# Three shared-expert down products behind the last routed tile of a decoder layer

**Trace summary.** How to read it: one execution, slowest core, us unless ns; L and a number is a source line. 1 busy time by engine, 2 the same in 40 slices (tenths; PEclk the granted TensorE clock), 3 DMA queues, 4 the chain that set the end, 5 groups by cost and what they waited for, 6 DMA issues and landing times.

```text
span 1583.3 us, 23811 instructions
## 1 busy us (share of the span) xinstructions
PE 1556.1 (98%) x7776; PEld 1332.6 (84%) x7777; DVE 1040.8 (66%) x2230; ACT 583.5 (37%) x997; POOL 455.2 (29%) x390
## 2 busy tenths in 40 slices
PE   7999999999999999999999999999999999999996
PEld 5888888888888888888888888888888889999995
DVE  4798877788887788787787778755663582222221
ACT  4444443434444434444344344333111322333332
POOL 3445332134223233222233221113200003332342
PEclk9999999999999999999999999999999999999998
DMA  7886764677976686985686777466631037778743
GB/s 288 280 315 221 231 220 138 236 289 263 307 278 225 249 307 242 305 302 211 247 308 248 298 295 277 138 212 194 235 100 48 7 114 217 233 194 264 220 86 40
DMA packets 106004, 351.70 MB, mean 222 GB/s; under 512 B 11248, under 2 KB 31728, under 8 KB 100400
## 3 DMA queue, kind: packets, MB, share of 16 engines
q1 hardware_dynamic: 92688, 312.63, 54.9%
q0 software_dynamic: 13216, 37.79, 10.2%
HBM read 227.18 MB, written 123.19 MB: 221 GB/s over the span
## 4 chain that ended last, share of the span: by engine, by line
PE 93%; DVE 3%; DMA 1%; POOL 1%; issue 1%; ACT 1%; POOLq 0%; SPq 0%; ACTq 0%; DVEq 0%
PE bank L366 30%; PE bank L368 30%; PE bank L367 30%; PE bank L1956 1%; PE bank L2075 1%; DMA rows<-x_rows,ids_e 0%; DMA resid<-x 0%; POOL store L669 0%; PE bank L2032 0%; DMA out<-x_early,ids_e 0%; DVE place_hot L1638 0%; DVE tile_vals L1648 0%; DVE resid L1476 0%; PE bank L1756 0%; PE bank L1755 0%
## 5 line engine op out<-in xcount | busy, mean ns | idle before, releaser
L711 POOL TENSOR_TENSOR probs<-probs,causal 128x256 f32<-128x256 f32 x126 | 90.7, 740 | 408.5 <-ACT probs L891 408.5
L368 PE MATMUL bank<-store,wqk 128*128 128x512 f32 x512 | 202.1, 395 | 0.0
L367 PE MATMUL bank<-store,wqk 128*128 128x512 f32 x512 | 201.8, 394 | 0.0
L366 PE MATMUL bank<-store,wqk 128*128 128x512 f32 x512 | 201.8, 394 | 0.0
L1284 DVE SCALAR_TENSOR_TENSOR resid<-bank,factor,resid 128x512 f32<-128x512 f32 x256 | 189.3, 741 | 1.2 <-PE bank L368 1.1
L669 POOL TENSOR_TENSOR pre_split<-pre_raw,pre_split 128x1528 fp32r<-128x1528 f32 x34 | 120.7, 3550 | 142.4 <-ACT pre_split L853 142.4
L889 ACT ACTIVATE probs<-bank 128x512 f32<-128x512 f32 x189 | 85.8, 528 | 131.2 <-PE bank L368 131.2
L368 PEld LDWEIGHTS bank<-store,wqk 128*128 128x128 f32 x512 | 96.0, 188 | 22.9
L367 PEld LDWEIGHTS bank<-store,wqk 128*128 128x128 f32 x512 | 96.0, 188 | 20.8
L366 PEld LDWEIGHTS bank<-store,wqk 128*128 128x128 f32 x512 | 96.0, 188 | 20.0 <-DMA wqk<-wqk_parts 0.2
L1315 DVE TRANSPOSE_TENSOR_REDUCE bank<-probs 128x16 f32<-128x512 f32 (+3 forms) x256 | 108.4, 492 | 0.0
(11 more groups left out here) (333 smaller groups left out, 3966.9 us busy)
## 6 DMA issues: line engine op xcount, KB each, us to landing
pre_parts<-pre_split SPq DMA_DIRECT2D x34, 1528.0 KB, 6.6
wqk<-wqk_parts SPq DMA_DIRECT2D x96, 512.0 KB, 5.0
pre_raw<-pre SPq DMA_DIRECT2D x34, 764.0 KB, 8.0
store<-wv_parts SPq DMA_DIRECT2D x12, 2048.0 KB, 9.4
wo<-wo_parts SPq DMA_DIRECT2D x48, 512.0 KB, 8.3
expert_w<-pre_parts SPq DMA_DIRECT2D x8, 2816.0 KB, 11.6
wqk_parts<-wqk SPq DMA_DIRECT2D x16, 1024.0 KB, 5.1
expert_w<-pre_parts SPq DMA_DIRECT2D x8, 1536.0 KB, 8.8
```

Of the source, the lines that this page charges most:

```text
L366: nc.tensor.matmul(out_ap, a_hi, b_hi, start=first, stop=False)
L367: nc.tensor.matmul(out_ap, a_hi, b_lo, start=False, stop=False)
L368: return nc.tensor.matmul(out_ap, a_lo, b_hi, start=False, stop=last)
L711: nc.gpsimd.tensor_tensor(diagonal, diagonal, causal[:, :, :], ALU.mult).then_inc(S["masked"], 1)
```

**Timings so far.**

| | before |
|---|---|
| time, median of 3 runs | 1586.21 us (1584.1 to 1586.29) |
| span of the profiled execution | 1583.3 us |
| PE busy | 1556.1 us, 98% |
| DVE busy | 1040.8 us, 66% |
| ACT busy | 583.5 us, 37% |
| POOL busy | 455.2 us, 29% |
| chain that ended last | PE 93%, DVE 3%, DMA 1%, POOL 1%, issue 1%, ACT 1% |

**Reference program.**

```python
x = x + attention(layernorm(x))                      # 4 x 512 tokens, width 512, 16 heads of 128
x = x + token_expert(layernorm(x), token_ids, ctx)   # one of 4 experts, chosen by token id
x = x + moe(layernorm(x))

def moe(x):                                          # 2048 tokens, width 512
    probs = softmax(x @ gate_w.T)                    # 8 experts
    weights, selected = top_k(probs, 2)
    weights = weights / (weights.sum(-1, keepdims=True) + 1e-20)
    out = silu(x @ shared_gate.T) * (x @ shared_up.T) @ shared_down.T     # inner width 704
    y = silu(x @ expert_gate[e].T) * (x @ expert_up[e].T) @ expert_down[e].T   # inner width 352, each e
    return out + sum over the 2 selected experts of weight * y
```

**Modification.**

`FULL_STEPS` goes from 6 to 3, so three fewer down products run between the up products. The order of the down products becomes `PLACES`: tiles 0 to 11, then 15, then 12, 13 and 14. The first 13 run in the shared stage as before. The last three (`LATE`) run at the end: one between the last two routed down products, two behind the last. The residual rows of these three tiles are stored to the output early, before their shared part is known, so that the scatter-adds can go on top. After the last scatter-add has landed, the three rows are loaded back from the output in one DMA, the three down products are added to them, and each is stored. The first routed expert's weights are loaded later, since three activations lie in their place for a while. The special handling of the last routed tile (split transposes in other banks) goes, and the pool's wait for stored tiles counts 14 transfers (13 tiles and the early store) in place of 16.

```diff
--- before.py
+++ after.py
@@ -38,7 +38,9 @@
 CLASSES = 3 * TOKEN_EXPERTS
 
 
-FULL_STEPS = 6
+FULL_STEPS = 3
+EARLY_FROM, LATE_FROM = 6, 12
+LATE = 3
 
 EXPERTS, TOPK, INNER = 8, 2, 352
 SHARED = 2 * INNER
@@ -142,9 +144,14 @@
         assert sb.at <= nc.sbuf_usable_end
 
 
-        early_acts = Region(raw_at)("early_acts", [P, FULL_STEPS - 1, SHARED])
+        early_acts = Region(raw_at)("early_acts", [P, LATE_FROM - 1 - EARLY_FROM, SHARED])
+        mid_acts = Region(weights_at)("mid_acts", [P, EARLY_FROM - FULL_STEPS, SHARED])
+        sb = Region(second_region + 4 * 2 * (UP + DOWN))
+        aT_hi_late = sb("aT_hi_late", [P, SC, P], F32R)
+        aT_lo_late = sb("aT_lo_late", [P, SC, P], F32R)
+        assert sb.at <= second_region + 4 * 2 * KC * SH_WIDTH
         sb = Region(first_region)
-        late_acts = sb("late_acts", [P, 3, SHARED])
+        late_acts = sb("late_acts", [P, LATE, SHARED])
         aT_hi_odd = sb("aT_hi_odd", [P, SC, P], F32R)
         aT_lo_odd = sb("aT_lo_odd", [P, SC, P], F32R)
         assert sb.at <= routing_at
...
@@ -387,21 +391,30 @@
 
             if t < FULL_STEPS or t == TILES - 1:
                 return act_sb[:, :]
-            if t < 2 * FULL_STEPS - 1:
-                return early_acts[:, t - FULL_STEPS, :]
-            if t == 2 * FULL_STEPS - 1:
+            if t < EARLY_FROM:
+                return mid_acts[:, t - FULL_STEPS, :]
+            if t < LATE_FROM - 1:
+                return early_acts[:, t - EARLY_FROM, :]
+            if t == LATE_FROM - 1:
                 return rows[:, 2:4, :].rearrange("p a d -> p (a d)")[:, 0:SHARED]
-            return late_acts[:, t - 2 * FULL_STEPS, :]
-
-        def odd(t):
-
-            return t >= FULL_STEPS and (t - FULL_STEPS) % 2
-
-        def aT_of(t):
-            return (aT_hi_odd, aT_lo_odd) if odd(t) else (aT_hi, aT_lo)
-
-        def aT_s(t, c0, c1):
-            return bank[(0 if odd(t) else AT) + c0 // KC][:, c0 % KC * P:(c0 % KC + c1 - c0) * P].rearrange("p (c n) -> p c n", n=P)
+            return late_acts[:, t - LATE_FROM, :]
+
+        PLACES = [*range(LATE_FROM), TILES - 1, *range(LATE_FROM, TILES - 1)]
+        LATE_AT = TILES - LATE
+        LATE_BANKS = (3, 0, 1)
+
+        def odd(n):
+
+            return FULL_STEPS <= n < LATE_AT and (n - FULL_STEPS) % 2
+
+        def aT_of(n):
+            if n == LATE_AT + 1:
+                return aT_hi_late, aT_lo_late
+            return (aT_hi_odd, aT_lo_odd) if odd(n) or n >= LATE_AT else (aT_hi, aT_lo)
+
+        def aT_s(n, c0, c1):
+            pair = (2, 6) if n >= LATE_AT else (0, 1) if odd(n) else (AT, AT + 1)
+            return bank[pair[c0 // KC]][:, c0 % KC * P:(c0 % KC + c1 - c0) * P].rearrange("p (c n) -> p c n", n=P)
 
         def xT_of(t):
             return (xT_odd[:, 0], xT_odd[:, 1]) if t % 2 else (xT_hi[:, :, :], xT_lo[:, :, :])
...
@@ -632,8 +645,6 @@
             for t in range(TURNED_FROM):
                 store_x3(t)
             sp.wait_ge(S["pre_stored"], 16 * PRE_JOBS)
-            sp.wait_ge(S["s_xT_ready"], 1)
-            load_expert(0)
             for t in range(TURNED_FROM, PT):
                 store_and_turn(t)
             turn_x3(PT - 1)
@@ -642,15 +653,26 @@
                 if t > PT:
                     turn_x3(t - 1)
             turn_x3(TILES - 1)
-            for t in range(TILES):
-                if t == TILES - 2:
+            late = slice(LATE_FROM, LATE_FROM + LATE)
+            sp.wait_ge(S["x_added"], LATE_FROM + LATE)
+            sp.dma_start(ov[:, late, :], resid[:, late, :]).then_inc(S["stored"], 16)
+            for n in range(LATE_AT):
+                if n == FULL_STEPS + 1:
+                    sp.wait_ge(S["s_aT_ready"], EARLY_FROM)
+                    load_expert(0)
+                if n == LATE_AT - 2:
                     sp.wait_ge(S["table_ready"], 1)
                     load_expert(1)
-                sp.wait_ge(S["s_y_out"], t + 1)
-                sp.dma_start(ov[:, t, :], resid[:, t, :]).then_inc(S["stored"], 16)
+                sp.wait_ge(S["s_y_out"], n + 1)
+                sp.dma_start(ov[:, PLACES[n], :], resid[:, PLACES[n], :]).then_inc(S["stored"], 16)
             for e in range(2, EXPERTS):
                 load_expert(e)
             sp.wait_ge(S["e_added"], 16 * ETILES)
+            sp.dma_start(resid[:, late, :], ov[:, late, :]).then_inc(S["late_loaded"], 16)
+            for n in range(LATE_AT, TILES):
+                sp.wait_ge(S["s_y_out"], n + 1)
+                sp.dma_start(ov[:, PLACES[n], :], resid[:, PLACES[n], :]).then_inc(S["late_stored"], 16)
+            sp.wait_ge(S["late_stored"], 16 * LATE)
 
         @block.gpsimd
         def _(pool):
@@ -814,7 +836,7 @@
             pool.wait_ge(S["ids_ready"], 1)
             for g in range(E_AHEAD):
                 gather(g)
-            pool.wait_ge(S["stored"], 16 * TILES)
+            pool.wait_ge(S["stored"], 16 * (LATE_AT + 1))
             for g in range(ETILES):
                 if g + E_AHEAD < ETILES:
                     gather(g + E_AHEAD)
...
@@ -1016,15 +1036,13 @@
                 nc.scalar.activation(act_sb[:, 0:INNER], bank[0][:, 0:INNER], ACT.Silu).then_inc(S["e_silu"], 1)
                 if g < ETILES - 1:
                     xT_high("e", g + 1)
-                    if g:
-                        y_copy_e(g - 1)
+                else:
+                    aT_high_s(LATE_AT)
+                if g:
+                    y_copy_e(g - 1)
                 if g == 0:
-                    act.wait_ge(S["s_y"], TILES - 1)
-                if g < ETILES - 1:
-                    aT_high("e", g)
-                else:
-                    aT_high_last("e")
-                    y_copy_e(g - 1)
+                    act.wait_ge(S["s_y"], LATE_AT - 1)
+                aT_high("e", g)
 
             def xT_high_s(t):
                 act.wait_ge(S["s_xT_ready"], t + 1)
@@ -1054,27 +1072,27 @@
                 if half == 0:
                     if 1 <= g <= FULL_STEPS:
                         act.wait_ge(S["s_aT_ready"], g)
-                    if g == FULL_STEPS:
+                    if g == EARLY_FROM:
                         act.wait_ge(S["s_xT_ready"], PT)
                         for j in range(2):
                             act.wait_ge(S[f"x3_stored{j}"], 16 * (PT // 2))
-                    if g == 2 * FULL_STEPS - 1:
+                    if g == LATE_FROM - 1:
                         for j in range(2):
                             act.wait_ge(S[f"x_y_stored{j}"], 16 * len(range(j, XTILES, 2)))
-                    if g == 2 * FULL_STEPS:
+                    if g == LATE_FROM:
                         act.wait_ge(S["s_xT_ready"], TILES - 3)
                         for j in range(2):
                             act.wait_ge(S[f"x3_stored{j}"], 16 * (TILES // 2))
                 lo, hi = ACT_PARTS[half]
                 nc.scalar.activation(act_of(g)[:, lo:hi], bank[2 * half][:, 0:hi - lo], ACT.Silu).then_inc(S["s_silu"], 1)
 
-            def aT_high_s(t):
-                act.wait_ge(S["s_aT_ready"], t + 1)
-                act.wait_ge(S["s_y"], t if t <= FULL_STEPS else t - 1)
-                if t == FULL_STEPS + 1:
+            def aT_high_s(n):
+                act.wait_ge(S["s_aT_ready"], n + 1)
+                act.wait_ge(S["s_y"], n if n <= FULL_STEPS or n == LATE_AT else n - 1)
+                if n == FULL_STEPS + 1:
                     act.wait_ge(S["s_xT_ready"], TILES)
                 for c0, c1 in aT_parts("s"):
-                    nc.scalar.activation(aT_of(t)[0][:, c0:c1, :], aT_s(t, c0, c1), ACT.Copy).then_inc(S["s_aT_hi"], 1)
+                    nc.scalar.activation(aT_of(n)[0][:, c0:c1, :], aT_s(n, c0, c1), ACT.Copy).then_inc(S["s_aT_hi"], 1)
 
             def exp_logits(n, t0, t1):
                 act.wait_ge(S["minus_max"], n)
@@ -1093,12 +1111,14 @@
                 if g == TILES - 2:
                     aT_high_s(FULL_STEPS)
             exp_logits(2, FIRST_ROUTED, TILES)
-            for t in range(FULL_STEPS + 1, TILES):
-                aT_high_s(t)
+            for n in range(FULL_STEPS + 1, LATE_AT):
+                aT_high_s(n)
             xT_high("e", 0)
             for g in range(ETILES):
                 step_e(g)
+            aT_high_s(LATE_AT + 1)
             y_copy_e(ETILES - 1)
+            aT_high_s(LATE_AT + 2)
 
         @block.vector
         def _(dve):
@@ -1470,10 +1490,12 @@
                 dve.wait_ge(S[f"x3_turned{t % 2}"], 16 * QUADS * (t // 2 - TURNED_FROM // 2) + 16 * QUADS)
                 turn(x3(t)).then_inc(S["s_xT_ready"], 1)
 
-            def shared_add(t):
-                dve.wait_ge(S["s_y"], t + 1)
-                row = resid[:, t, :]
-                nc.vector.tensor_tensor(row, bank[y_bank(t)][:, :], row, ALU.add).then_inc(S["s_y_out"], 1)
+            def shared_add(n):
+                if n >= LATE_AT:
+                    dve.wait_ge(S["late_loaded"], 16)
+                dve.wait_ge(S["s_y"], n + 1)
```

(142 more changed lines are left out.)

**Outcome.** The edit hardly moved the run time (-0.43%).

| | before | after |
|---|---|---|
| time, median | 1586.25 us (1584.1 to 1589.05, 4 runs) | 1578.39 us (1577.97 to 1579.88, 4 runs) |
| ratio | 1 | 0.9957, interval 0.9945 to 0.9968 |
| span of the profiled execution | 1583.3 us | 1576.2 us |

The kernel became faster by 7.9 us by the medians, and by 5.1 to 8.7 us by the interval. Seventeen runs of the kernel before have a median of 1585.11 us; against that it is 6.7 us. The span fell by 7.1 us. The prediction was 1582.4 us, with 1579.8 as its lower end.

The account below looks back on a forecast made before the run. TensorE bounds the shared and routed stretches, serial scatter-adds the end. Span 1567.9 + 4 + 2.1 + 2.0 + 0.5 + 3.45 = 1580.0 against 1583.3; with half a microsecond of filled waits 3.8 us less: 1582.4 us, range 1579.8 to 1585.4.

Parts of the forecast that it names:

- 3.45 us of closing work: At the kernel's end: what remains of 8.95 us after a 5.5 us scatter-add, expected again behind the last store.
- Three downs gone: In the shared expert's up steps: three down products with transposes leave, 4.52 us each, 13.56 us in all.
- The fear that the denser steps would make VectorE hold TensorE: In the shared expert's 7.74 us steps: VectorE's adds and statistics would hold TensorE for 2 to 3 us.
- Routed tiles 13.6 us earlier: After the shared stage: routing, gathers and all routed tiles start 13.6 us earlier.
- One down back: Ahead of the last routed down: one down product returns, delaying the last routed tile's copy by 4.52 us.
- Scatter-add to landing: At the end: the last scatter-add, issued at 1562.4, takes 5.5 us and lands at 1567.9.
- Load of 768 KB: Behind the last scatter-add: loading three rows back takes 4 us, estimated from a 256 KB store's 2.0 us.
- Three adds with handoffs: Behind the load: three adds of 0.69 us, 2.1 us together, and some 0.5 us of handoffs.
- Last store: Behind the three adds: a last store of 2.0 us, in series.
- TensorE's last step: At the end of the routed tiles: TensorE's waits in its last step are filled, saving about half a microsecond.
- The way to the other side: Dense up steps hold TensorE 2 to 3 us and the load takes 7 us: 1588 us; slower had chance 0.07.

**Why the direction was right and the size was not.**

The forecast was 1582.4 us, range 1579.8 to 1585.4 us, against 1578.39 us measured. A down is one down product of the shared expert with its transposes; the copy of a routed tile is ScalarE's, right ahead of that tile's scatter-add.

**The main cause of the gain.** Work of a full engine went into a tail in which that engine was idle. Three down products (13.4 us of TensorE by the span of the up products, 145.25 to 131.87 us) left the busy middle. One came back ahead of the last routed tile: the step between the last two copies of routed tiles grew from 2.58 to 6.97 us, by 4.4 us. Two ran behind it, in the shadow of the last scatter-add and the load back. With 12 of the 17 matmuls of each of these two left out the time was 1577.91 us, against 1578.39 us with them. The tail from the last copy to the end grew by only 2.3 us (1583.3 - 1570.37 = 12.9 us before, 1576.2 - 1561.01 = 15.2 us after), although 9 us of load, adds and stores were put behind the last landing. Together with 0.7 us lost between the shared stage and the routed tiles, this is 13.4 - 0.7 - 4.4 - 2.3 = 6.0 us of the 7.1 us by which the span fell; the other 1.06 us stood in the trace before the change could act.

**The step that failed: 3.45 us of closing work put behind the last store.** The prediction took the scatter-add and something behind it as the end of the kernel before. It cut the 8.95 us between the last scatter-add's issue and the end into 5.5 us to land and 3.45 us of closing work, and carried the latter over to the new end. It was no closing work of whichever engine is last. It was GpSimd's own drain, one of the instructions that each engine's queue runs when it leaves the program: 8.9 us from 1574.1 to 1583.0, which outlasted the landing at 1579.1 by 4 us. In the changed kernel the drain runs from 1561.9 to 1570.8, beside the load back, and only 0.4 us stand behind the last landing. This is 3.0 us of the miss of 4.0 us. The added transfers show it on the kernel before: with load back and three stores alone put behind its last scatter-add, 7.9 us of serial work cost 3.9 us (interval 2.7 to 6.2). And with load back and stores taken out of the changed kernel, the span ended 0.5 us behind the last add and 0.3 us behind the drain; the kernel took 1573.95 us in place of 1578.39 us.

The Trainium skill (VectorE: DVE Perf Modes, "The DRAIN you can't avoid") tells of drains of about 12 ns on all five engines, from the instructions that the runtime puts ahead of and behind a program. SyncE's took 7 ns here, but GpSimd's took 7.1 to 9.0 us, and the measurement decides. The Trainium skill (Perfetto Trace Analysis, "Sequencer-only Instruction (DRAIN, etc)") says that such a row starts when its semaphores are satisfied. By that rule its length is no semaphore wait, and the trace agrees: with GpSimd made to wait for the landing first, the drain began at 1579.0 and still took 7.1 us.

**The other terms, measured against forecast.**
- Three downs gone, 13.56 us: 13.4 us in the up products. The fear that the denser steps would make VectorE hold TensorE did not come true; the steps without a down stayed at 7.74 us.
- Routed tiles 13.6 us earlier: the copy before the last came 13.75 us earlier (1567.79 to 1554.04), of which 1.06 us is the earlier start of the trace and 12.7 us is left. Some 0.7 us were lost between the last activation product and the first copy. Of it 0.4 us are in the stretch to the first gather (43.66 to 44.04 us), and this repeats: 43.66 to 43.69 us in three traces without the change, 43.98 to 44.04 us in three with it. Its cause stays open. The rest, 0.3 us, is no more than spread: from the first gather to the first copy it takes 21.0 to 21.6 us without the change and 20.9 to 21.3 us with it.
- One down back, 4.52 us: 4.4 us.
- Scatter-add to landing, 5.5 us: 4.8 us (1562.07 to 1566.9). The forecast had taken issue to next issue, which holds 0.7 to 0.8 us between the landing and the next issue.
- Load of 768 KB, an estimate of 4 us: 4.8 us. Three adds with handoffs, 2.6 us: 1.95 us, as the adds run back to back. Last store, 2.0 us: 2.1 us.
- TensorE's last step, half a microsecond of waits filled: the last copy came at 1561.01 for 1561.3, but with the trace 1.06 us early, so no such gain can be seen.

With 0.4 us in place of 3.45 us the forecast would have been a span of 1576.5 us and a time of about 1579.4 us, just below the stated range, and 1 us from the median of 1578.39. The misses of the other terms and the trace's earlier start are about 1 us each or less, of both signs; that they nearly cancel is luck.

**The way to the other side.** For a slower kernel the prediction needed a load of 7 us and a hold of 2 to 3 us in the dense steps. The load took 4.8 us and the hold did not appear.

**What to carry to other kernels.**

Where the end of a kernel is a serial chain of transfers, look for an engine that is idle under it and has work elsewhere with no reader but the output. Here two of three moved downs ran under the chain, and this was worth 9 us of load, adds and stores, of which some 5 us showed. Before a remainder at the end of the span is carried over to a changed kernel, find out whose it is, from the closing instructions of every queue: a tail that belongs to one engine can go into the shadow when another engine has the last work. In the kernel before, GpSimd issued the last work and the kernel paid its drain, 4 us beyond the landing; in the changed kernel SyncE had the last work, and the drain ended 5.4 us before the end.

**What the runs showed of the hardware.**

- GpSimd's closing drain behind its indirect DMAs took 7.1 us from an idle engine, and 8.9 to 9.0 us where it is counted from before the last issue had ended. SyncE's took 7 ns. ScalarE's took 0.6 to 0.9 us, TensorE's and VectorE's 0.3 to 3.7 us; before and after the change these lie for the most part beside work that the engine had not yet finished.
- GpSimd's drain does not wait for the DMA to land: in the kernel before it ended 7.1 us behind the end of GpSimd's last issue, with the landing 3.2 us into it; behind a wait for the landing it had the same 7.1 us.
- What the 7.1 us are made of was not tried, nor whether they depend on the number of DMAs that GpSimd had issued.
